# Windowed attention: the rotated partner of q and k by DMA swaps of rows instead of a second projection, and each value row projected once

## What was changed

The swapped projections go. DVE multiplies the one projection by the sine table as well, with the table's rows permuted beforehand, into `rot_b`; four DMAs from SBUF to SBUF (32 partitions each, 256 KB for a unit) put its row halves in each other's place in `rot_c`, and POOL adds `rot_a` and `rot_c`. A projection takes one PSUM bank, and two units alternate between two banks. DVE's first product now waits for ACT's square too. Values are projected for four blocks of 128 tokens, and two DMAs copy them to the partitions where the other windows need them. The keys are stored so that an even window reads its own keys first, and the mask follows. The weight pack is 1,024 columns shorter. The order of the work on PE, ACT and DVE is woven anew.

```diff
-        rot_a, rot_b = sb("rot_a", [P, 2, T]), sb("rot_b", [P, 2, T])
+        rot_a, rot_b, rot_c = sb("rot_a", [P, 2, T]), sb("rot_b", [P, 2, T]), sb("rot_c", [P, 2, T])
...
-        VALUE, SUM = (0, 1, TURN, TURN + 1, OUT, TURN, TURN + 1, OUT), NORM
+        VALUE, SUM = (0, 1, TURN, TURN + 1), NORM
...
+                def swap(u):
+                    sp.wait_ge(partner.sem, partner.at(u + 1))
+                    for q in range(4):
+                        to, of = slice(q * DH // 2, (q + 1) * DH // 2), slice((q ^ 1) * DH // 2, ((q ^ 1) + 1) * DH // 2)
+                        sp.dma_start(rot_c[to, u % 2, :], rot_b[of, u % 2, :]).then_inc(swapped[u % 2].sem, 16)
+                def both_orders():
+                    sp.wait_ge(va.sem, va.at(BLOCKS // 2))
+                    sp.wait_ge(vb.sem, vb.at(BLOCKS // 2))
+                    sp.dma_start(by_parity[0:WIN, :, 0, :], by_parity[0:WIN, :, 1, :]).then_inc(spread_v.sem, 16)
+                    sp.dma_start(by_parity[WIN:P, 1:, 0, :],
+                                 by_parity[WIN:P, 0:BLOCKS - 1, 1, :]).then_inc(spread_v.sem, 16)
+                swap(0)
+                swap(1)
+                if split is not None:
                     split.load_next(sp)
+                for u in range(2, 2 * PAIRS):
+                    if u == 4:
+                        both_orders()
+                    swap(u)
...
                     u = unit(p, isk)
-                    if u:
-                        pe.wait_ge(rota.sem, rota.at(u))
-                    c, names = slice(p * P, (p + 1) * P), ("wk", "wkr") if isk else ("wq", "wqr")
-                    for r, name in enumerate(names):
-                        h, l = both(name)
-                        pe.matmul(ps[:, PROJ + r, :], lhsT=h[:, c], rhs=hTh[:, WIN:], start=True, stop=False)
-                        pe.matmul(ps[:, PROJ + r, :], lhsT=l[:, c], rhs=hTh[:, WIN:], start=False, stop=False)
+                    if u >= 2:
+                        pe.wait_ge(rota.sem, rota.at(u - 1))
+                    (h, l), c, out = both("wk" if isk else "wq"), slice(p * P, (p + 1) * P), ps[:, PROJ + u % 2, :]
+                    pe.matmul(out, lhsT=h[:, c], rhs=hTh[:, :], start=True, stop=False)
+                    pe.matmul(out, lhsT=l[:, c], rhs=hTh[:, :], start=False, stop=False)
...
-                def values(w):
+                def values(m):
...
-                    c = slice(w * WIN, (w + 2) * WIN)
-                    three_passes(pe, ps[:, VALUE[w], :], (hTh[:, c], hTl[:, c]), both("wv"), True,
+                    c = slice(m * P, (m + 1) * P)
+                    three_passes(pe, ps[:, VALUE[m], :], (hTh[:, c], hTl[:, c]), both("wv"), True,
                                  True).then_inc(vp.sem, 1)
...
                 project(0, 1)
+                project(0, 0)
                 values(0)
-                project(0, 0)
                 k_norm(0)
                 values(1)
                 project(1, 1)
                 q_norm(0)
                 values(2)
                 project(1, 0)
-                scores(0)
                 values(3)
                 k_norm(1)
-                values(4)
+                scores(0)
+                q_norm(1)
                 project(2, 1)
-                values(5)
-                q_norm(1)
+                project(2, 0)
                 k_norm(2)
-                values(6)
-                values(7)
-                project(2, 0)
-                q_norm(2)
                 scores(1)
                 turn(0)
+                q_norm(2)
                 project(3, 1)
                 weigh(0)
+                project(3, 0)
                 k_norm(3)
-                project(3, 0)
...
                 square(0, 0)
                 k_roots(0)
+                copy_values(0)
                 square(1, 1)
-                copy_values(0)
+                q_roots(0)
                 copy_values(2)
-                q_roots(0)
                 square(1, 0)
+                k_roots(1)
                 probs(0, 0)
                 probs(0, 1)
+                q_roots(1)
                 square(2, 1)
-                q_roots(1)
-                copy_values(4)
-                k_roots(1)
                 square(2, 0)
-                copy_values(6)
...
                     pool.wait_ge(rota.sem, rota.at(u + 1))
-                    dst = kf[:, p, WIN:] if isk else qf[:, p, :]
-                    pool.tensor_tensor(dst, rot_a[:, u % 2, :], rot_b[:, u % 2, :], ALU.add).then_inc(rotb.sem, 1)
+                    pool.wait_ge(swapped[u % 2].sem, swapped[u % 2].at(u // 2 + 1))
+                    a, c = rot_a[:, u % 2, :], rot_c[:, u % 2, :]
+                    if isk:
+                        a, c = (x.rearrange("p (w o k) -> p w o k", o=2, k=WIN) for x in (a, c))
+                    pool.tensor_tensor(keys_of(p) if isk else qf[:, p, :], a, c, ALU.add).then_inc(rotb.sem, 1)
...
-                    dve.tensor_tensor(rot_b[:, u % 2, :], ps[:, PROJ + 1, :], rot[:, 2 * isk + 1, :], ALU.mult)
                     dve.wait_ge(squared.sem, squared.at(u + 1))
-                    dve.tensor_tensor(rot_a[:, u % 2, :], ps[:, PROJ, :], rot[:, 2 * isk, :],
+                    dve.tensor_tensor(rot_b[:, u % 2, :], ps[:, PROJ + u % 2, :], rot[:, 2 * isk + 1, :],
+                                      ALU.mult).then_inc(partner.sem, 1)
+                    dve.tensor_tensor(rot_a[:, u % 2, :], ps[:, PROJ + u % 2, :], rot[:, 2 * isk, :],
                                       ALU.mult).then_inc(rota.sem, 1)
...
                 rotate(0, 1)
+                keep_k(0)
                 rotate(0, 0)
-                keep_k(0)
+                copy_values(1)
+                keep_q(0)
                 rotate(1, 1)
-                keep_q(0)
-                copy_values(1)
-                row_max(0, 0)
-                rotate(1, 0)
-                row_max(0, 1)
                 copy_values(3)
                 keep_k(1)
+                rotate(1, 0)
+                row_max(0, 0)
+                row_max(0, 1)
                 keep_q(1)
+                rotate(2, 1)
                 sum_inverse(0, 0)
-                rotate(2, 1)
+                keep_k(2)
+                rotate(2, 0)
                 sum_inverse(0, 1)
-                keep_k(2)
-                copy_values(5)
-                rotate(2, 0)
                 keep_q(2)
-                copy_values(7)
                 row_max(1, 0)
                 copy_turned(0)
                 row_max(1, 1)
```

More of the change, by code:

```diff
@@ L72 @@
                       ("ln_b", 1)])
+MAMBA_OVERLAY = MAMBA_RING * HALF * T + HALF * DI + 2 * HALF * P
 CELL_PACK = offsets([("w_in", P), ("w_a", P), ("w_b", P), ("w_v", P), ("w_out", P), ("b_a", 1), ("b_b", 1), ("b_v", 1)])
-FFN_PACK = offsets([("wq", 512), ("wqr", 512), ("wk", 512), ("wkr", 512), ("wv", 512), ("wo", 512), ("w1", 2 * HID),
+FFN_PACK = offsets([("wq", 512), ("wk", 512), ("wv", 512), ("wo", 512), ("w1", 2 * HID),
                     ("w2", 3 * P), ("b1", 6), ("ln_g", 1), ("ln_b", 1), ("b2", 1),
-                    ("qs", 1), ("qsr", 1), ("ks", 1), ("ksr", 1)])
+                    ("qs", 1), ("ks", 1)])
 FFN_CUT = FFN_PACK["w2"][1]
@@ L195, in load_ffn @@
 def load_ffn(pr, sp, ffn):
-    sp.dma_start(pr.ffn_raw[:, :], ffn[0][:, 0:FFN_CUT]).then_inc(pr.ffn_in[0], 16)
+    sp.dma_start(pr.ffn_raw[:, 0:FFN_CUT], ffn[0][:, 0:FFN_CUT]).then_inc(pr.ffn_in[0], 16)
 def build_sel(pr, dve):
@@ L1151, in load_next @@
         sp.wait_ge(self.w_low.sem, self.w_low.at(len(FFN_PIECES)))
-        sp.dma_start(pr.ffn_raw[:, :], self.ffn[1][:, 0:FFN_CUT]).then_inc(pr.ffn_in[1], 16)
+        sp.dma_start(pr.ffn_raw[:, 0:FFN_CUT], self.ffn[1][:, 0:FFN_CUT]).then_inc(pr.ffn_in[1], 16)
     def high(self, act, pieces):
@@ L1191, in sb, with keys_of, window_keys @@
             return pr.sb(name + tag, shape, dt, ctx)
-        hTh, hTl = sb("hTh", [P, WIN + T], F32R), sb("hTl", [P, WIN + T], F32R)
+        hTh, hTl = sb("hTh", [P, T], F32R), sb("hTl", [P, T], F32R)
         sq = sb("sq_", [P, 2, T])
-        rot_a, rot_b = sb("rot_a", [P, 2, T]), sb("rot_b", [P, 2, T])
+        rot_a, rot_b, rot_c = sb("rot_a", [P, 2, T]), sb("rot_b", [P, 2, T]), sb("rot_c", [P, 2, T])
         qf = sb("qf", [P, PAIRS, T])
         kn = sb("kn", [P, PAIRS, T])
-        kf = sb("kf", [P, PAIRS, WIN + T])
+        BLOCKS = NW // 2
+        SIDE = (BLOCKS + 1) * WIN
+        kf = sb("kf", [P, PAIRS * 2 * SIDE + SIDE])
+        def keys_of(p):
+            at = p * 2 * SIDE
+            return kf[:, at:at + 2 * SIDE].rearrange("p (o w k) -> p w o k", o=2, k=WIN)[:, 1:, :, :]
+        def window_keys(rows, p, w):
+            own = p * 2 * SIDE + (w // 2 + 1) * WIN
+            step = SIDE if w % 2 else SIDE - WIN
+            return kf[rows, own:own + 2 * step].rearrange("p (o k) -> p o k", o=2)[:, :, 0:WIN]
         cr, cq = sb("cr", [P, PAIRS * NW]), sb("cq", [P, PAIRS * NW])
         V = sb("V", [P, NW, HEADS * DH])
```

(111 more changed lines are left out.)

## The computation

```
h = shift_token(x)                    # features 64..127 come from the token before
q, k, v = split(h @ wqkv, 3)          # 8 heads of 64
q = l2norm(q) * qs;  k = l2norm(k) * ks
q = q * cos * scale + rotate_half(q) * sin * scale
k = k * cos / scale + rotate_half(k) * sin / scale
o = local_attention(q, k, v)          # windows of 64 tokens; each sees itself and the one before
x = x + o @ wo
```

## The kernel as it stood

| | before |
|---|---|
| time, median of 2 runs | 766.71 us (766.11 to 767.3) |
| the profiled execution's own time | 774.16 us |
| its span, slowest core | 772.4 us |
| busy: PE, DVE, ACT, POOL | 652.5, 540.4, 439.8, 454.2 us |
| attention stages of that core, start to end | 463.0 to 516.9, 534.2 to 591.6, 628.0 to about 684, 701.0 to 755.2 us |
| 701.0 to 740.0: busy PE, DVE, ACT, POOL | 35.27, 25.07, 22.38, 21.35 us |
| granted clock in 463 to 500, 540 to 580, 660 to 701, 701 to 740 | 0.95, 0.81, 0.77, 0.96 |

### Its profile

How to read it: one execution, slowest core, us unless ns; L and a number is a source line. 1 busy time by engine, 2 the same in 40 slices (tenths; PEclk the granted TensorE clock), 3 DMA queues, 4 the chain that set the end, 5 groups by cost and what they waited for, 6 DMA issues and landing times. The chain is left out here.

```text
span 772.4 us, 9919 instructions; the slowest of 8 cores (756.7 to 772.4 us)
## 1 busy us (share of the span) xinstructions
PE 652.5 (84%) x3208; PEld 436.7 (57%) x3208; DVE 540.4 (70%) x840; ACT 439.8 (57%) x1055; POOL 454.2 (59%) x376
## 2 busy tenths in 40 slices
PE   5899997787768798779999969868997879978986
PEld 3588885222223232357888846646775647756665
DVE  5888766699967999567666757657664545645655
ACT  5477676644417444165666764774575636654664
POOL 2599884399915999055888845663362114514442
PEclk8999999869887677778889999997887758778997
DMA  7900002000000000030000023000000000000000
GB/s 190 325 0 1 1 1 53 22 0 1 1 0 0 0 1 0 0 111 0 1 1 1 1 109 111 1 3 0 1 2 2 17 0 1 3 1 1 1 2 15
DMA packets 4307, 18.90 MB, mean 24 GB/s; under 512 B 1312, under 2 KB 1952, under 8 KB 2848
## 3 DMA queue, kind: packets, MB, share of 16 engines
q1 hardware_dynamic: 4256, 18.27, 7.3%
HBM read 18.01 MB, written 0.26 MB: 24 GB/s over the span
## 5 line engine op out<-in xcount | busy, mean ns | idle before, releaser
L892 POOL TENSOR_TENSOR dBu_mamba<-dtu_mamba,Bs_mamba 128x1024 f32<-128x1024 f32 x30 | 123.5, 4145 | 4.5 <-DVE dtu_mamba L965 2.8
L570 POOL TENSOR_TENSOR hlm<-hm,hhm 128x512 fp32r<-128x512 f32 x90 | 125.1, 1390 | 1.2 <-ACT hhm L527 1.0
L907 DVE TENSOR_TENSOR_SCAN hs_mamba<-dA_mamba,dBu_mamba 128x1024 f32<-128x1024 f32 x32 | 104.3, 3264 | 0.2
L520 ACT ACTIVATE sgm<-banks 128x512 f32<-128x512 f32 x92 | 55.1, 599 | 75.8 <-PE banks L446 75.6
L298 DVE TENSOR_TENSOR gum<-banks,sgm 128x512 f32<-128x512 f32 x88 | 60.7, 689 | 49.7 <-ACT sgm L520 49.6
L763 PE MATMUL banks<-ffn_raw,ident 128*128 128x512 f32 x128 | 84.3, 798 | 6.4 <-DVE ffn_raw L924 6.4
L442 PE MATMUL banks<-xhm,wghm 128*128 128x512 f32 x184 | 77.2, 419 | 7.3 <-DVEq L294 5.0
L446 PE MATMUL banks<-xlm,wghm 128*128 128x512 f32 x184 | 76.0, 413 | 0.0
L443 PE MATMUL banks<-xhm,wglm 128*128 128x512 f32 x184 | 75.5, 411 | 0.0
L1465 ACT ACTIVATE Prf<-banks,nbf,cqf 128x128 f32<-128x128 f32 x128 | 57.1, 475 | 11.0 <-DVE nbf L1646 10.8
L306 DVE TENSOR_TENSOR hm<-banks,gum 128x512 f32<-128x512 f32 x88 | 58.8, 680 | 2.1 <-PE banks L453 0.9
(11 more groups left out here) (263 smaller groups left out, 1618.0 us busy)
## 6 DMA issues: line engine op xcount, KB each, us to landing
expert_raw<-in_experts SPq DMA_DIRECT2D x7, 1152.0 KB, 15.1
ffn_raw<-in_ffn SPq DMA_DIRECT2D x2, 2069.0 KB, 9.3
rot<-in_consts SPq DMA_DIRECT2D x2, 1024.0 KB, 7.3
mamba_w<-in_mamba SPq DMA_DIRECT2D x2, 696.0 KB, 6.5
expert_raw<-in_experts SPq DMA_DIRECT2D x2, 192.0 KB, 4.2
expert_raw<-in_experts SPq DMA_DIRECT2D x1, 384.0 KB, 5.4
cell_w<-in_cell SPq DMA_DIRECT2D x1, 321.5 KB, 2.9
X<-in_x SPq DMA_DIRECT2D x1, 256.0 KB, 2.6
```

The costliest lines, as they stand in the source:

```text
L520: act.activation(sg[:, q % 2, :], ps[:, 2 + q % 2, :], ACT.Silu).then_inc(silu.sem, 1)
L570: pool.tensor_tensor(hl[:, j % RING, :], h[:, j % HRING, :], hh[:, j % RING, :].bitcast(F32), ALU.subtract).then_inc(low.sem, 1)
L892: pool.tensor_tensor(dBu[:, slot, :, :], dtu[:, :, :], Bs[:, slot, :].unsqueeze(1).to_broadcast([P, HALF, T]), ALU.mult).then_inc(driven.s ...
L907: dve.tensor_tensor_scan(hs[:, slot, :, :].rearrange("p h t -> p (h t)"), dA[:, slot, :, :].rearrange("p h t -> p (h t)"), dBu[:, slot, :, ...
```

## Expected

The chain of softmax and norms, not PE's passes, was taken to bound each stage: about 1 of 8.3 us kept per stage, 4 in all, plus 1 from the weight pack, minus about 1 for a load; 762 us, within 746 to 778.

## On the chip

Run time went up by 2.8%.

The kernel became slower: 787.54 us (785.14 to 792.56, 9 runs) against 767.33 us of the kernel before beside it; the ratio is 1.0276, with a 95% interval of 1.0249 to 1.0304. The profiled execution's slowest core took 785.8 us against 772.4. In some executions the cores of one die run at a lower clock and take longer; the ratios leave such runs out, but the slowest core of the kernel before stands on such a die (0.859 for 0.904 on the other), and the clocks of 0.81 and 0.77 shown for it before are its own, as on core 1 no attention stage had less than 0.94.

The account below looks back on a forecast made before the run.

Parts of the forecast that it names:

- A swap costs 2.6 to 3.1 us, by the load of X with 256 KB in 2.6 us: Between DVE's multiply and POOL's addition: each rotated partner's DMA takes 2.6 to 3.1 us, like the nearest 256 KB load.
- swaps slower than 4 us each: Side case on the slower side: DMAs of rotated partners over 4 us each would give 775 us; no separate chance given.
- The head of a stage, from the first cast to the first row maximum, stays at about 14.5 us: Start of each attention stage: summed terms from keys to scores give about 14.5 us, against 14.95 before.
- From the first maximum to the next pair's 13 to 14 us: Within a stage, pair 0 to pair 1: reordered softmax and norm work still adds up to 13 to 14 us, 13.4 before.
- POOL's wait ahead of a normalisation costs one to two of three us for pair 3: Later in a stage: in-order POOL waits for a swap, costing one to two of about three us that PE gives back.
- The second layer's load of weights goes ahead of the third swap once and takes about 1 us back: DMA order: the 9.3 us load precedes the third swap once, taking back about 1 us.
- PE's clock: Attention stages: passes taken as starting 0.23 us apart; PE time taken out is 33 us, more where granted clock is lower.
- 33 us of PE's passes are worth little: Four attention stages: of 8.3 us of PE removed in each, only about 1 us is kept, 4 in all.

## Review

### Why the prediction was wrong

The prediction was 762 us, within 746 to 778, from the sum that the swaps would eat most of what PE gave back. The measured 787.5 us lies outside, on the slower side.

**The main cause** is the time between DVE's product and POOL's addition that the swap of each rotated partner takes, in a chain that sets the end. It was 4.0 us: SP issued the four DMAs of a unit one after another, 0.575 us each, so that the last was issued 1.8 us after the first, and that one landed 2.0 us later. With the four DMAs of a unit replaced by one of the same 256 KB, the time from product to addition was 2.45 us and the kernel took 767.5 us, that is, 20 us less and as much as before the change (ratio 1.0012). With four DMAs of a quarter of the bytes it took 787.4. With no swaps at all it took 760.0.

Point by point:

- *A swap costs 2.6 to 3.1 us, by the load of X with 256 KB in 2.6 us.* This step failed. The row was of one DMA, and the diff has four for each unit, in one queue. One DMA did take 2.45 us from product to addition; four took 4.0 (28 of 32 first q's between 3.95 and 4.03). I had named "swaps slower than 4 us each" as a side case. They came out at about 4, but its price of 775 us was over 12 us too low as well.
- *The head of a stage, from the first cast to the first row maximum, stays at about 14.5 us.* It took 17.4, the mean over all stages and cores, and two terms of the sum were too small. The product of q, which stands on DVE behind the keeping of k's norm, ended 8.5 us after the cast and not 7.4. The swap took 4.1 on the mean and not 2.6 to 3.1. The rest came out near its terms: q's sum and the scaled keys 2.5 for 2.6, the scores and the start of the maximum 2.3 for 1.5 to 2. With no swaps the head took 14.3 us, which is the forecast figure only by chance, since that one counted a swap.
- *From the first maximum to the next pair's 13 to 14 us.* It took 12.1, against 13.4 before. This was too pessimistic, and is the one stretch that became clearly shorter.
- *POOL's wait ahead of a normalisation costs one to two of three us for pair 3.* Both size and place were off. The stretch from the maximum of pair 2 to that of pair 3 took 9.3 us for 5.7 on core 1, a loss of 3.6. With the normalisation moved ahead of the wait the kernel still took 786.8 us. With no swaps the stretch took 4.9. By the trace what bound was the last q, whose swap holds back the last keys and, through them, the scores of pair 3.
- *The second layer's load of weights goes ahead of the third swap once and takes about 1 us back.* It did, in the first stage: behind it the four DMAs of that swap landed after 6.7 to 7.2 us on core 1 and not after 2.0. The first stage took 60.1 us on the mean of the cores, the other three 58.0 to 58.3, so this term was nearer 2.
- *PE's clock.* The prediction took passes at 0.23 us and did not ask what waits do to them. In the stages of the core least held back the granted clock fell from 0.94-0.97 to 0.81-0.85. With 24 useless passes a stage put into PE's waits the kernel took 776.9 us, 10.7 us less, so that much can be had through the clock. But most of it was won at the head of a stage, where the kernel before also ran its first passes at the lower clock. How much of the loss went through the clock is not separated, nor how much of the clock's fall is from the waits and how much from the lighter work: with no swaps it was still 0.87 to 0.91.
- *33 us of PE's passes are worth little.* That part held. With no swaps at all, 144 passes fewer, together with the fewer copies of values and the shorter weight pack, brought 7.5 us (ratio 0.9901). On core 1 the four stages summed to 208.6 us against 212.8, which is all of the 3.9 us that this core's span shrank by.

What a kernel with the true swap in one or two issues would take was not tried; the one DMA in place of four copied rows straight. Nor was an order tried in which DVE makes q's product ahead of keeping k's norm. In the fourth stage of core 1 q's square was there 3.0 us before the product began, so by estimate up to 3 us of the swap could be hidden at the head.

### What to carry to other kernels

When a step moves from an engine into a DMA, price the whole chain: all issues of the queue that does it, one after another, and the landing of the last, not the landing time of one transfer; then ask which in-order engine waits for it and what stands behind that wait. Look also at what stands ahead of the product that the DMA carries, since a wait there delays the whole chain. Bytes cost next to nothing here (a quarter of them brought 0.2 us) and issues did not. An engine that was the busiest may give back little when its work is cut (7.5 us for 144 passes), and if the cut leaves it waiting, some of what remains can run at the lower clock.

### What the runs showed of the hardware that was not expected

- An SBUF-to-SBUF DMA cost SP about the same whatever it moved: 0.575 us for 32 rows of 2 KB, 0.624 for 8 rows, 0.465 for 128 rows, and 0.6 to 0.7 for the copies of V with 512 or 384 KB. It landed after 2.0 us with 64 KB and 2.3 with 256, but after 6.7 to 7.2 behind the load of a weight pack in the same queue.
- Work that nobody reads made the kernel 10.7 us faster: 24 bf16 passes a stage in PE's waits, with the clock of core 1's first two stages up from 0.81 and 0.82 to 0.92 and 0.94.
